# A graph attention layer on one core: column blocks of 2048, 1024 and 1024, a factor held in PSUM, and a quarter of the first block's weights on GpSimd

## The diff under test

The output columns are now handled as three blocks of 2048, 1024 and 1024. The loads of the last two blocks pair two tiles j with 1024 columns each, so that a load is still 1 MB, taken from HBM in pieces of 1 KB (256 columns) instead of rows of 8 KB. r is no longer kept in SBUF: exp and cap are done on a small array `e_rows`, and matmuls with a one-hot matrix `pick` spread it over the partitions into PSUM banks, from where VectorE reads it. In the first block, VectorE and ScalarE handle 1536 of 2048 columns, and GpSimd makes the last 512 of each load in three instructions. The maximum of g is found through a transpose and a diagonal. The four first v tiles are made ahead of the others. The two passes over the last four loads are gone: the third block ends in two parts of four tiles, and the endings of the first two blocks are interleaved with later loads. Most of Wh is now made between the first loads.

```diff
-PART_TILES = (8, 4, 4)
-PIECES = ((0,), (1, 2))
+PARTS = ((0, 0, 8), (0, 8, 8), (1, 0, 8), (2, 0, 4), (2, 4, 4))   # block, first tile, tiles
+TAIL = (3, 4)
+SUM_BANKS = ((3, 4, 5), (0, 1, 2), (5, 6, 7))
+R_BANK = (0, 6, 3)
...
+        def tiles_of(n):
+            if n < B_FROM:                    # 32
+                return ((n, 0),)
+            pair = (n - B_FROM) % HALF_LOADS  # 16
+            return ((2 * pair, 0), (2 * pair + 1, HALF))
...
         @block.sync
+            for n in range(RING, TOTAL):
+                sp.wait_ge(mask_ready, masked(n - RING))
+                if RING < n < RING + B_FROM:
+                    sp.wait_ge(edges_ready, n - RING)
+                if n < B_FROM:
+                    sp.dma_start(ring[:, n % RING, :], adj[0, n]).then_inc(adj_landed[n % RING], 16)
+                    continue
+                first = HALF // QUARTERS * (block_of(n) - 1)
+                for jt, at in tiles_of(n):
+                    sp.dma_start(ring[:, n % RING, at:at + HALF].rearrange("p (c n) -> p c n", c=QUARTERS),
+                                 adj[1, jt].rearrange("p (c n) -> p c n", c=QUARTERS)
+                                 [:, :, first:first + HALF // QUARTERS]).then_inc(adj_landed[n % RING], 16)
...
         @block.gpsimd
+            def cap(n):
+                ...
+                pool.tensor_scalar(capped[:, n % 2, :], r_own[:, :], 1.0, q[:, n:n + 1], ALU.min, ALU.max)
+            def find_edges(n):
+                ...
+                pool.tensor_scalar(edges[:, n % 2, :], ring[:, n % RING, last_quarter], 1.0, 0.0,
+                                   ALU.min, ALU.max).then_inc(edges_ready, 1)
+            def own_weights(n):
+                ...
+                pool.tensor_tensor(probs[:, n % PROBS, last_quarter], capped[:, n % 2, :], edges[:, n % 2, :], ALU.mult)
+            for n in range(1, TOTAL):
+                if n + 1 < B_FROM:
+                    cap(n + 1)
+                    find_edges(n + 1)
+                if n < B_FROM:
+                    own_weights(n)
+                if n == WEIGH_AT[0]:          # 2
+                    weigh(slice(OWN, JH), 2)
+                if n == WEIGH_AT[1]:          # 6
+                    weigh(slice(JH, JT), 4)
...
         @block.vector
+                for jt, at in tiles_of(n):
+                    wide = BLOCK - BANK if blk == 0 else HALF
+                    made = dve.scalar_tensor_tensor(out=probs[:, n % PROBS, at:at + wide],
+                                                    in0=banks[:, R_BANK[blk] * BANK:R_BANK[blk] * BANK + wide],
+                                                    scalar=q[:, jt:jt + 1], in1=mask[:, n % MASKS, at:at + wide],
+                                                    op0=ALU.max, op1=ALU.min)
+            for step in (turn_den, turn_low, turn_high):
+                for p in TAIL:
+                    step(p)
+            for step in (divide, add_h, add_exp, average, centre, sum_squares):
+                for p in TAIL:
+                    step(p)
+            for p in TAIL:
                 invert(p)
+                scale(p)
...
         @block.tensor
+            def spread_r(blk, c, bank, first, cols, at):
+                half, row = c // 2, (0 if blk == 0 else 2) + c % 2
+                pe.matmul(ps[:, bank, first:first + cols], pick[quarter(row), :], e_rows[quarter(row), half, at:at + cols],
+                          start=True, stop=True).then_inc(r_ready, 1)
+            def add_load(n):
+                blk = block_of(n)
+                if n:
+                    pe.wait_ge(probs_ready, n)
+                    pe.wait_ge(own_probs_ready, min(n, B_FROM - 1))
+                tiles = tiles_of(n)
+                wide = BLOCK // len(tiles) // QUARTERS
+                for i, (jt, at) in enumerate(tiles):
+                    for part in (DEN, LOW, HIGH):
+                        for c in range(QUARTERS):
+                            mm = pe.matmul(ps[quarter(c), SUM_BANKS[blk][part], 0:wide],
+                                           v[:, jt, part * SQUARE:(part + 1) * SQUARE],
+                                           probs[:, n % PROBS, at + c * wide:at + (c + 1) * wide],
+                                           start=(jt == 0), stop=(jt == JT - 1))
...
-            make_f(0)                         # eight of them, 512 columns each
+            spread_r(0, 0, 0, 0, BANK, 0)     # four of 512 columns, then eight of 256 among the loads
...
+                if n == WH_AT[1]:
+                    make_wh(0, 1, SPARE[1], OWN * SQUARE, BANK, wh_made)
```

More of the change, by code:

```diff
@@ L59 @@
 PROBS = 4
-SETS = ((0, 1, 2), (3, 4, 5))
-SPARE = (6, 7)
[L62 to L75, removed]
+OWN = 4
+WARM = (5, 2)
+A_LOADS = 32
+HALF_LOADS = 16
+B_FROM = A_LOADS
+C_FROM = A_LOADS + HALF_LOADS
+TOTAL = A_LOADS + 2 * HALF_LOADS
+SUM_BANKS = ((3, 4, 5), (0, 1, 2), (5, 6, 7))
+R_BANK = (0, 6, 3)
+LOW, HIGH, DEN = range(3)
+SMALL = 3
+Z_BANKS = (6, 7)
+OWN_BANKS = (4, 5)
+SPARE = (6, 7)
+PARTS = ((0, 0, 8), (0, 8, 8), (1, 0, 8), (2, 0, 4), (2, 4, 4))
+TAIL = (3, 4)
+TURN_AT = (33, 35, 49)
+DIVIDE_AT = (34, 37, 50)
+EXTEND_AT = (34, 37, 50)
+ADD_H_AT = (36, 40, 52)
+EXP_AT = (39, 42, 54)
+ADD_EXP_AT = (38, 41, 53)
+AVERAGE_AT = (39, 43, 54)
+CENTRE_AT = (41, 44, 55)
+SQUARE_AT = (45, 48, 59)
+SUM_SQ_AT = (44, 46, 58)
+SCALE_AT = (46, 49, 60)
+WH_AT = (None, 0, 3, 4)
+TURN_WH_AT = (0, 1, 4, 5)
+WEIGH_AT = (2, 6)
+SUM_X_AT = 8
+SPREAD_X_AT = 9
+MEAN_AT = 12
+R_B_AT = 24
+R_C_AT = 44
 def gat_layer(nc, xt, xn, weights_in, adj, out):
@@ L83, in gat_layer @@
     N = 2 * xt.shape[1]
-    LOADS = adj.shape[1]
-    JT = LOADS
+    JT = adj.shape[1]
     JH = JT // 2
     V = D + SQUARE
[L88 to L96, removed]
+    HALF = BLOCK // 2
+    assert 2 * D == P and 2 * SQUARE == D and N == BLOCKS * BLOCK and JT == A_LOADS == 2 * HALF_LOADS
     with ExitStack() as ctx:
@@ L198, in gat_layer @@
+        edges_ready = sem("edges_ready")
+        own_probs_ready = sem("own_probs_ready")
+        sums_ready = sem("sums_ready")
         probs_used = sem("probs_used")
-        early_turned = sem("early_turned")
         dev_tried = sem("dev_tried")
[L202 to L205, removed]
@@ L239, in piece_of, with sem_by_part @@
[L239 to L244, removed]
+        def sem_by_part(name):
+            return [sem(f"{name}{p}") for p in range(len(PARTS))]
+        dve_steps = sem_by_part("dve_steps")
+        pool_steps = sem_by_part("pool_steps")
+        act_steps = sem_by_part("act_steps")
+        centred = sem_by_part("centred")
@@ L264, in _ @@
         def _(sp):
-            sp.dma_start(weights_s[:, :], weights_in).then_inc(w_landed, 16)
             for w in range(2):
-                cols = slice(w * N // 4, (w + 1) * N // 4)
+                cols = slice(w * HALF, (w + 1) * HALF)
                 sp.dma_start(xt_s[:, cols], xt[:, cols]).then_inc(xt_landed[w], 16)
[L269 to L294, removed]
@@ L298, in _ @@
+            for p in range(len(PARTS)):
+                sp.wait_ge(y_ready[p], 1)
+                sp.dma_start(out[:, x_cols(p)], flat(h_s[p][:, :, :])).then_inc(y_stored[p], 16)
+            for p in range(len(PARTS)):
+                sp.wait_ge(y_stored[p], 16)
         @block.gpsimd
@@ new lines, in _ @@
+            make_first_mask(0)
+            act.wait_ge(biases_ready, 2)
+            exp_rows(0)
+            act.activation(q[:, :], gt[:, :, SQUARE // 2], ACT.Exp, bias=bias_q[:, :], scale=1 - SLOPE)\
+               .then_inc(q_ready, 1)
+            act.activation(v[:, :, D], gt[:, :, SQUARE // 2], ACT.Exp, bias=bias_w[:, :], scale=SLOPE)\
+               .then_inc(w_ready, 1)
+            exp_rows(1)
+            make_first_mask(1)
+            keep_r()
+            make_mask(1)
+            for n in range(2, TOTAL):
+                make_mask(n)
+                if n == SUM_X_AT:
@@ new lines, in _ @@
+                if n == MEAN_AT + MASKS:
+                    act.wait_ge(mean_ready, 2)
+                    act.activation(exp_wh[:, :], exp_wh[:, :], ACT.Exp).then_inc(exp_mean_ready, 1)
+                for p in range(TAIL[0]):
+                    if n == EXP_AT[p]:
+                        exp_h(p)
+                    if n == SQUARE_AT[p]:
+                        square(p)
+            for p in TAIL:
+                exp_h(p)
+            act.wait_ge(small_ready, 2)
+            act.activation(dev_try[:, :], eps_s[:, :], ACT.Sqrt).then_inc(dev_tried, 1)
@@ new lines, in turn_own, with turn_wh @@
+            def turn_own(part):
+                dve.wait_ge(own_made, part + 1)
+                dve.transpose(v[:, 0:OWN, part * SQUARE:(part + 1) * SQUARE],
+                              ps[:, OWN_BANKS[part], 0:OWN * SQUARE].rearrange("p (t s) -> p t s", s=SQUARE))\
+                   .then_inc(own_turned, 1)
+            def turn_wh(k):
+                half, part = k // 2, k % 2
+                first = OWN if half == 0 else 0
+                dve.wait_ge(wh_made, k + 1)
```

(135 more changed lines are left out.)

720 lines of the change are left out of this document (300 added, 420 removed).

## The computation

```python
N, D = 4096, 64                    # x: [4096, 64] f32, adj: [4096, 4096] int32 of 0 and 1
Wh = x @ W                         # W: [64, 64]
e = leaky_relu((Wh @ a1)[:, None] + (Wh @ a2)[None, :], 0.2)
att = softmax(where(adj > 0, e, -9e15), axis=1)
h = elu(att @ Wh)
out = layernorm(x + h, axis=-1)    # eps 1e-5
```

## Baseline

| | before |
|---|---|
| device time, median of 3 runs | 213.96 us (213.56 to 214.76) |
| span of the profiled execution (its own device time was not kept) | 211.4 us |
| TensorE matmul busy | 187.3 us (89%) |
| VectorE busy | 192.7 us (91%) |
| ScalarE busy | 138.4 us (65%) |
| GpSimd busy | 41.1 us (19%) |
| DMA | 70.63 MB; some 425 GB/s from 11 to 153 us, mean 334 GB/s |
| chain that ended last | TensorE 39%, VectorE 34%, issue 14%, ScalarE 6% |

### Profiler output for the unedited kernel

How to read it: one execution, slowest core, us unless ns; L and a number is a source line. 1 busy time by engine, 2 the same in 40 slices (tenths; PEclk the granted TensorE clock), 3 DMA queues, 4 the chain that set the end, 5 groups by cost and what they waited for, 6 DMA issues and landing times.

```text
span 211.4 us, 4260 instructions
## 1 busy us (share of the span) xinstructions
PE 187.3 (89%) x1718; PEld 60.9 (29%) x1718; DVE 192.7 (91%) x192; ACT 138.4 (65%) x103; POOL 41.1 (19%) x34
## 2 busy tenths in 40 slices
PE   7898998999999999999999997999999999996000
PEld 6232323332332322322332321222222222453000
DVE  0469989999999999997899999999999999999994
ACT  2277799969887778722999374786787764631142
POOL 2030030000000000000007483000000079606660
PEclk9999999999999999999999999999999999999555
DMA  5999999999999999999999999999997653100002
GB/s 167 347 431 423 422 425 429 428 425 423 423 433 420 425 428 426 425 423 428 431 419 429 426 423 428 428 423 428 425 387 261 205 201 149 50 3 0 0 0 99
DMA packets 14896, 70.63 MB, mean 334 GB/s; under 512 B 1312, under 2 KB 6048, under 8 KB 7328
## 3 DMA queue, kind: packets, MB, share of 16 engines
q1 hardware_dynamic: 14880, 70.39, 81.2%
HBM read 69.34 MB, written 1.05 MB: 333 GB/s over the span
## 4 chain that ended last, share of the span: by engine, by line
PE 39%; DVE 34%; issue 14%; ACT 6%; DMA 2%; POOL 2%; DVEq 0%; SPq 0%; ACTq 0%; POOLq 0%
PE ps L787 37%; DVE probs L474 20%; ACT mask L370 4%; DMA xt_s<-in_xt 2%; DVE probs L490 2%; DVE res_s L561 1%; DVE row_sum L566 1%; PE ps L752 1%; POOL xe_s L326 1%; DVE sq_sum L581 1%; PE ps L736 1%; DVE res_s L554 1%; DVE cent_s L575 1%; DVE den_s L518 1%; POOL xe_s L329 1%
## 5 line engine op out<-in xcount | busy, mean ns | idle before, releaser
L787 PE MATMUL ps<-probs,v 128*32 128x512 f32 x1440 | 157.7, 594 | 4.1 <-DVE probs L474 3.3
L474 DVE SCALAR_TENSOR_TENSOR probs<-r,q,mask 128x2048 f32<-128x2048 f32 x59 | 139.5, 2385 | 5.8 <-ACT mask L370 2.9
L370 ACT ACTIVATE mask<-ring 128x2048 bf16<-128x2048 int32 x59 | 110.9, 1905 | 23.6 <-DVE probs L474 15.7
L787 PEld LDWEIGHTS ps<-probs,v 128*32 128x32 f32 x1440 | 45.8, 110 | 114.8 <-issue 93.3
L326 POOL TENSOR_TENSOR xe_s<-edgeless_elu,iso 128x256 f32<-128x256 f32 (+1 forms) x6 | 9.8, 1626 | 93.3 <-DVE den L531 93.3
L341 POOL TENSOR_TENSOR rstd<-var,minus_half 128x8 f32<-128x8 f32 (+1 forms) x4 | 10.5, 2621 | 43.3 <-DVE var L584 43.0
L381 ACT ACTIVATE mask<-ring 128x1024 bf16<-128x1024 int32 x8 | 8.5, 1058 | 7.1 <-DVE probs L474 5.7
L800 PE MATMUL ps<-probs,v 128*32 128x256 f32 x192 | 10.5, 379 | 0.0
L490 DVE SCALAR_TENSOR_TENSOR probs<-r,q,mask 128x1024 f32<-128x1024 f32 x8 | 10.1, 1320 | 0.0
L329 POOL TENSOR_TENSOR xe_s<-xe_s,xn_s 128x256 f32<-128x256 f32 (+1 forms) x6 | 9.7, 1620 | 0.5
L386 ACT ACTIVATE exp_s<-h_s 128x256 f32<-128x256 f32 (+1 forms) x6 | 2.9, 481 | 9.7 <-DVE h_s L547 9.7
(11 more groups left out here) (72 smaller groups left out, 73.9 us busy)
## 6 DMA issues: line engine op xcount, KB each, us to landing
ring<-in_adj SPq DMA_DIRECT2D x59, 1024.0 KB, 14.5
ring<-in_adj SPq DMA_DIRECT2D x8, 512.0 KB, 4.1
xt_s<-in_xt SPq DMA_DIRECT2D x2, 512.0 KB, 5.0
ring<-in_adj SPq DMA_DIRECT2D x4, 256.0 KB, 6.8
xn_s<-in_xn SPq DMA_DIRECT2D x2, 512.0 KB, 12.6
out<-cent_s SPq DMA_DIRECT2D x2, 256.0 KB, 2.5
out<-cent_s SPq DMA_DIRECT2D x4, 128.0 KB, 1.9
weights_s<-in_weights SPq DMA_DIRECT2D x1, 129.0 KB, 2.1
```

The lines of the kernel that those rows point to most:

```text
L370: act.activation(mask[:, slot % MASKS, :], ring[:, slot, :], ACT.Relu).then_inc(mask_ready, 1)
L474: dve.scalar_tensor_tensor(out=probs[:, slot % PROBS, :], in0=r[:, b * BLOCK:(b + 1) * BLOCK], scalar=q[:, bass.ds(jt, 1)], in1=mask[:, sl ...
L787: mm = pe.matmul(ps[quarter(c), SETS[b][part], :], v[:, jt, quarter(part)], probs[:, n % PROBS, c * BANK:(c + 1) * BANK], start=(jt == 0), ...
```

## On the chip

Faster: a run takes 1.2% less time than it did.

The changed kernel took 211.11 us (median of 4 runs, 210.87 to 211.70) beside 214.20 us for the kernel before on the same chip: ratio 0.988, 95% interval 0.983 to 0.993. The profiled execution took 210.97 us with a span of 209.2 us, 1.8 us apart. It is faster, as forecast, but 6 us above the forecast of 205.

What follows compares the result with a forecast made beforehand. TensorE was taken to bound the loads: start 16.5 us, 166 us of loads, some 6 of added matmuls and about 2 of gaps end near 191; the tail gives 202.5, and 2.6 to device time 205 us, range 199 to 216.

Steps and rivals of the forecast that it cites:

- TensorE's pace: In the stream: TensorE sets the pace of the loads; 64 loads at 2.6 us are 166 us.
- spreads and make_wh among the loads: In the stream: three make_wh and eight short spreads add some 6 us, where two make_f added 2.
- The start: In front of the stream: first sums at an estimated 16.5 us instead of 19.5, after r's spread and half a load's weighing.
- Gaps in the stream: Between the first and last sums: about 2 us of gaps are left.
- VectorE falls behind only in the endings: In the stream: VectorE handles three quarters of the first block and lags only in the second and third blocks' endings.
- The tail: Behind the last matmul: 11 us, as before from the divide to the end, plus a transpose, ending at 202.5 us.
- The step from span to device time: After the span: 2.6 us between span and device time, taking 202.5 us to 205.
- GpSimd: forecast 2.3 us per load: First block: about 2.3 us per load, 1.04 for the 512-column product and half that for each of two one-input steps.
- The feared 19 us: First block: GpSimd, held off by VectorE, needs 3.2 us per load; 19 us longer, 224 us total. Any slowdown over 0.5%: 0.16.
- The 1 KB pieces: Loads in 1 KB pieces: 333 GB/s at full share, 3.1 us per load.
- the ring's lead: Loads in 1 KB pieces: the lead of the ring just covers the 0.5 us per load that they lack.

## Looking back

### Why the prediction missed: the direction was right, and the gain was a third of the forecast

**The main cause of what was measured.** The change wins 7.1 us behind the last matmul (from 17.7 to 10.6 us), most of it because the second block's ending runs during the third block; with that ending alone put back behind the last matmul the kernel took 214.2 us, level with the kernel before (ratio 1.0035), with a tail of 15.8 us. It pays 5.5 us of this back between the first and the last matmul (179.6 us against 174.1), and wins 0.6 us in front. The other 1.9 us of the shorter tail no run tells apart.

**Where the gain went.** The 64 loads are 164.8 us of sums in both kernels. Before, 2.8 us of other matmuls stood among them and 6.5 us of gaps; after, 6.1 us of other matmuls (those that make Wh, the spreads of r over the partitions, the mean) and 8.7 us of gaps. So of the 5.5 us 3.3 are added matmuls and 2.2 are added gaps. In the last 32 loads (89.5 us against 87.2) VectorE sets the pace: a load takes 2.4 us of its time against TensorE's 2.58, so it has some 0.2 us of room per load, and each load that carries a step of an ending needs 3.0. Close behind it stand the loads: in pieces of 1 KB they came at 349 GB/s, 3.0 us per MB, where rows of 8 KB had come at 420. Leaving out the endings of the first two blocks gave 89.2 us for these 32 loads (with an early start, from which the loads held it back), rows of 4 KB alone gave 89.5, and both together 84.6, which is TensorE's 82.4, its spreads and 0.7. Whoever lifts only one of the two limits meets the other.

**TensorE's pace.** The forecast said that TensorE sets the pace at 2.6 us per load, and that spreads and make_wh among the loads add some 6 us. Measured: 2.575 us, and 4.6 + 1.5 = 6.1 us. These two terms held.

**The start: forecast 16.5 us, measured 18.9.** This step failed. The weights of the layer, issued from ScalarE's queue beside the first loads, were used at 5.50 us instead of 3.49; no run took this back. After an idle stretch of TensorE from 12.7 to 14.6 us its granted clock was 0.5, its level of 1.2 GHz, from 15.3 to 22.2 us, and four spreads took 3.12 us. With dummy matmuls in the idle stretches the clock stayed full, the spreads took 2.09, the first sum came at 17.45, and the kernel took 209.9 us. The forecast had no term for the clock.

**Gaps in the stream: forecast 2 us, measured 8.7.** This is the term that was mis-sized most. That VectorE falls behind only in the endings was true of the last 32 loads, but three endings lie there, of some 5 us of VectorE each, against 0.2 us of room per load. The gaps there are 5.6 us, of which 4.9 went when the endings of the first two blocks and the 1 KB pieces were both taken away. The sum could have been done from the kernel before: it had 6.5 us of gaps itself, 4.8 of them in its last 32 loads, with 2.39 us of VectorE per load and steps of an ending of 0.6 us and more. The other 3.1 us lie in the first twelve loads. The step from the first load to the second took 4.8 us, which TensorE itself filled, at half clock until 22.2 us and with a make_wh. At full clock it still took 4.6, as the sums waited for VectorE's last part of the first load, and GpSimd's first quarter was ready only 0.15 us before the second load's sums. Without any work of GpSimd on the weights the first twelve loads took as long (36.5 us against 36.3), so GpSimd alone is not the cause; how the 3.1 us divide among the clock, VectorE and GpSimd stays open.

**The tail: forecast 11.5 us with the transpose, measured 10.6.** This held. The step from span to device time was taken as 2.6 us, from a median and one execution; within one execution it is 1.8.

**GpSimd: forecast 2.3 us per load, measured 2.6.** The forecast's own terms, 1.04 and twice half of it, add up to 2.1. The product of 512 columns took 1.285 us, not 1.04, and the two one-input steps 0.707 and 0.613. The 1.04 came from an operation whose second input is one value per tile, repeated; in the changed kernel such operations on 512 columns took 1.04 us too, and those with two full inputs 1.28. So GpSimd is a hair slower than TensorE, and loads 7 to 11 went at 2.62 to 2.64 us. The feared 19 us of it being held off by VectorE didn't come: before, such a product took 3.08 us beside VectorE instructions with two inputs in SBUF, and the same step took 1.04 after, with r in PSUM. VectorE's 1536 columns took 1.81 us with GpSimd at work and 1.80 without.

```profile
18.50 0.74 DVE L437 SCALAR_TENSOR_TENSOR probs<-r_own,q,mask 128x512 f32<-128x512 f32 x1
18.58 1.22 POOL L289 TENSOR_SCALAR capped<-r_own,q 128x512 f32<-128x512 f32 x1 [16.27 <-ACT r_own L387]
...
108.39 1.04 POOL L316 TENSOR_TENSOR xe_s<-edgeless,iso 128x512 f32<-128x512 f32 x1 [4.84 <-DVE den L480]
109.51 1.28 POOL L319 TENSOR_TENSOR xe_s<-xe_s,xn_s 128x512 f32<-128x512 f32 x1
```

The Trainium skill, "SBUF — State Buffer", section "SBUF: two separate sides", says that a VectorE instruction with two SBUF inputs and a GpSimd instruction that reads SBUF hold their shared ports as an exclusive lock; both traces agree with it (3.08 us against 1.04, and after, a one-input step of GpSimd took 1.22 us beside a VectorE instruction with r in SBUF and 0.69 us otherwise). But the relief had nothing to relieve: with VectorE making the whole first block the kernel took 211.6 us against 211.1, as 2.55 us per load is still below TensorE's 2.575. The idle time that it bought VectorE lies in the first block, and the last 32 loads took 89.5 us with it and without it: four buffers of weights can't carry it there.

**The 1 KB pieces: forecast 333 GB/s, and that the ring's lead just covers it.** The rate measured 349. That the lead covers the rest failed for the stream that was forecast, and another wait hid it. The last mask, which needs the last load, started between 189.1 and 189.3 us in all five kernels with these pieces, whether the first sum came at 17.1 us or at 19.6. With the endings of the first two blocks left out, ScalarE waited 25.7 us for loads from 125 us on, and the last matmul ended at 196.4 us, 5.4 us behind the 191 of the forecast; that kernel took 208.95 us (one run). In the changed kernel the gaps pushed the last matmul to 198.5 us, so the loads had some 2 us to spare. Even with the 2 us of gaps of the forecast these pieces would have held the time at some 209 us, not 205 (an estimate: 196.4, the tail of 10.6, and 1.8 from span to time). The Trainium skill, "DMA: Bandwidth & Descriptors", section "Why small descriptors are slow (HBM only)", names a fixed cost per packet; the order here agrees with it: 1 KB gave 348 GB/s, 4 KB 407 and 8 KB 420.

### What to carry to other kernels

When an engine is relieved, ask first whether the engine behind it is already the slower one in that stage, and whether the buffers can carry the time won to where it is needed; here 23 us taken off VectorE in one stage were worth under 1 us. Work moved from behind the stream into it costs the difference between its length and the room of the engine there, so count both per load. When two limits lie side by side, an experiment that lifts one shows little of either: lift both, one at a time and together, and note when each stream began. And beside the sum of an engine's terms, work out when the last load can land: here the loads alone ruled out the forecast.

### What the runs showed of the hardware that was not expected

- The same front gave different starts of the stream in different executions. The first sum came at 17.05 and 17.06 us where TensorE's clock was full from 9.0 and 9.3 us on and fell to half at 15.8 and 16.2, behind the spreads, which took 2.1 us; it came at 18.9 to 19.6 us where the half clock began at 12.8 to 15.3 us and fell on the spreads (3.1 to 3.8 us). The four runs with rows of 4 KB took 209.0, 209.1, 211.3 and 211.5 us, with a mean granted clock of 0.975 in the first two and 0.964 to 0.967 in the others.
- VectorE reads r from PSUM nearly as fast as from SBUF: 1024 columns with r in PSUM took 1.27 us, two of them 2.47, where one instruction of 2048 from SBUF took 2.34 to 2.39.
- GpSimd's one-input step on 512 columns took 0.61 to 0.71 us, its two-input step 1.28 with two full inputs and 1.04 with one value per tile as the second. The Trainium skill, "GPSIMD Engine Reference", section "3.1 Elementwise — side-by-side cycle accounting", puts the cost of a two-input operation down to the two inputs taking turns on the read port; that the second input makes the step longer agrees with it, by a factor of about 2 here.
